# Mixture-of-experts layer on one Trainium2 core: padding at the head of each expert's region, and tiles counted back from its last row

### Which function is being tuned?

```python
x = x + xattn(layernorm(x), ctx, ctx, ...)
h = layernorm(x).reshape(1600, 256)
scores = sigmoid(h @ gate_w.T)                 # 32 experts
# 8 groups of 4 experts; the best 4 groups; of them the best 8 experts
combine = weights of the 8 chosen experts, else 0     # [1600, 32]
routed[t] = sum over chosen e of combine[t, e] * (silu(h[t] @ w_gate[e].T) * (h[t] @ w_up[e].T)) @ w_down[e].T
shared = silu(h @ sh_gate.T) * (h @ sh_up.T) @ sh_down.T
x = x + routed + shared
```

### What does the change do?

Padding now stands at the head of each region, 128 rows at row 2048 e, in one DMA early in SyncE's queue. The sent rows start at row 128 of the region (`dest` is the place + 127 instead of - 1). Tiles are counted back from an expert's last row: the first tile starts at 2048 e + 128 + (count - 128 * tiles), so that it holds the padding that is needed and the last tile ends with the last row. For this the table needs one more row vector, summed up over experts by a third matmul (`step_b`), the count of the expert behind each (`n_two`, from a second count matmul on a view shifted by one expert), and a start value (`first_start`). `padding`, `pads`, `pads_at`, `pads_out` and `base_row` are gone. `late_count` now begins with p = 6, `count(5)` stands at i = 15 and `places(5)` at i = 16 ahead of everything else of that i. SyncE loads the registers of the first 8 tiles before it waits for the padding and the sent rows.

```diff
-        so_far = keep("so_far", [S, NB + 1, NE], BF16)
+        so_far = keep("so_far", [S, NB + 2, NE], BF16)
...
-        late_count = lambda p: 2 * p + 6 >= NB
+        late_count = lambda p: 2 * p + 6 > NB
...
-        def padding(queue, engine, half):
-            for first_one in range(half * NE // 2, (half + 1) * NE // 2, LOADED):
-                for at in registers(engine, pads[0:1, first_one:first_one + LOADED], PAD_ROWS - CAP + T):
-                    queue.dma_start(recs[bass.ds(at, P), :], pad_rec[:]).then_inc(pads_out, 16)
...
             sp.wait_ge(pad_ready, 2)
+            sp.dma_start(recs[0:PAD_ROWS, :].rearrange("(e c) r -> c e r", c=CAP)[0:P],
+                         pad_rec[:].unsqueeze(1).to_broadcast([P, NE, REC])).then_inc(pad_out, 16)
             sp.dma_start(recs[PAD_ROWS:PAD_ROWS + P, :], pad_rec[:]).then_inc(pad_out, 16)
...
             sum_start(NG - 1)
-            sp.wait_ge(pads_at, 1)
-            padding(sp, mybir.EngineType.SP, 0)
             sp.wait_ge(table_ready, 1)
-            sp.wait_ge(pad_out, 16)
-            sp.wait_ge(pads_out, 16 * NE)
-            sp.wait_ge(rows_out, 16 * NB * TOPK)
             for i in range(NT):
...
                     places_of = registers(mybir.EngineType.SP, table[0:1, 0, some], PAD_ROWS)
+                if i == 0:
+                    sp.wait_ge(pad_out, 32)
+                    sp.wait_ge(rows_out, 16 * NB * TOPK)
...
-            pool.memset(so_far[:, 0, :], 0.0).then_inc(numbers_ready, 1)
+            pool.memset(so_far[:, 0::NB + 1, :], 0.0).then_inc(numbers_ready, 1)
...
-                    pool.iota(base_row[:], [[CAP, NE]], base=0, channel_multiplier=0, **any_type).then_inc(numbers_ready, 1)
...
-            a.wait_ge(pads_at, 1)
-            padding(a, mybir.EngineType.Activation, 1)
...
-                v.tensor_scalar(dest[:, two, :], first[:], -1.0, None, ALU.add).then_inc(dest_ready, 1)
+                v.tensor_scalar(dest[:, two, :], first[:], P - 1.0, None, ALU.add).then_inc(dest_ready, 1)
...
-                v.tensor_tensor(pads[:], ps[0:1, 7, 2:2 + NE], base_row[:], ALU.add).then_inc(pads_at, 1)
-                then(v.tensor_copy(n_col[:], ps[0:NE, 7, 0:1]))
-                then(v.tensor_scalar(more[:], tile_rows[:], n_col[:], None, ALU.is_lt))
+                then(v.tensor_copy(n_two[:], ps[0:NE, 7, 0:2]))
+                then(v.tensor_tensor(more[:], tile_rows[:].unsqueeze(1).to_broadcast([NE, 2, MAX_TILES]),
+                                     n_two[:].unsqueeze(2).to_broadcast([NE, 2, MAX_TILES]), ALU.is_lt))
                 with nc.allow_low_precision("counts up to 13"):
                     v.tensor_reduce(tiles_b[:], more[:], AX.X, ALU.add).then_inc(tiles_ready, 1)
+                v.wait_ge(tiles_ready, 1)
+                then(v.scalar_tensor_tensor(short[:], tiles_b[:], -float(P), n_two[:], ALU.mult, ALU.add))
+                then(v.tensor_tensor(step_b[:], short[:, 1:2], short[:, 0:1], ALU.subtract),
+                     v.tensor_scalar(first_start[:], short[0:1, 0:1], float(P), None, ALU.add))
...
-                then(v.tensor_scalar(table[:, 0, 0:NT], place_row[:], float(P), float(PAD_ROWS), ALU.mult, ALU.min))
+                then(v.scalar_tensor_tensor(place_row[:], place_row[:], float(P), ps[0:1, 7, 340:340 + NT], ALU.mult, ALU.add))
+                then(v.tensor_scalar(place_row[:], place_row[:], first_start[:], None, ALU.add))
+                then(v.tensor_scalar(table[:, 0, 0:NT], place_row[:], 1.0, float(PAD_ROWS), ALU.mult, ALU.min))
...
-                if 6 <= i < NB and i % 2 == 0:
+                if 6 <= i <= NB and i % 2 == 0:
                     places((i - 6) // 2)
...
-                if i == NB:
-                    places(NPAIR - 3)
...
                 if late_count(p):
                     t.wait_ge(ot_ready, NB)
+                elif 2 * p + 6 == NB:
+                    t.wait_ge(diff_ready, RG * NB)
...
-                if 5 <= i < NB - 1 and i % 2 == 1:
-                    count((i - 5) // 2)
-                if i == NB:
-                    count(NPAIR - 3)
-                if i > NB and i % 2 == 1:
+                if i >= 5 and i % 2 == 1:
                     count((i - 5) // 2)
...
-            t.matmul(ps[0:1, 7, 2:2 + NE], ones_b[0:S, 0:1], so_far[:, NB, :], start=True, stop=True, skip_group_check=True).then_inc(count_psum, 1)
+            t.matmul(ps[0:NE, 7, 1:2], so_far[:].rearrange("p b e -> p (b e)")[:, NB * NE + 1:(NB + 1) * NE + 1], ones_b[0:S, 0:1],
+                     start=True, stop=True, skip_group_check=True).then_inc(count_psum, 1)
...
+            t.matmul(ps[0:1, 7, 340:340 + NT], step_b[:], past[:], start=True, stop=True, skip_group_check=True)
```

More of the change, by code:

```diff
@@ L104, in block_kernel @@
         base_b = keep("base_b", [S, NE], BF16)
-        base_row = keep("base_row", [1, NE])
         tile_rows = keep("tile_rows", [NE, MAX_TILES])
         tile_no = keep("tile_no", [NE, NT])
-        n_col = keep("n_col", [NE, 1])
-        more = keep("more", [NE, MAX_TILES])
-        tiles_b = keep("tiles_b", [NE, 1], BF16)
+        n_two = keep("n_two", [NE, 2])
+        more = keep("more", [NE, 2, MAX_TILES])
+        tiles_b = keep("tiles_b", [NE, 2], BF16)
+        short = keep("short", [NE, 2])
+        step_b = keep("step_b", [NE, 1], BF16)
+        first_start = keep("first_start", [1, 1])
         ends = keep("ends", [NE, 1])
@@ L113, in block_kernel @@
         place_row = keep("place_row", [1, NT])
-        pads = keep("pads", [1, NE], U32)
         table = keep("table", [1, 3, NT + 1], U32)
@@ L190, in block_kernel @@
         rows_out = sem("rows_out")
-        count_psum = sem("count_psum"); pads_at = sem("pads_at"); tiles_ready = sem("tiles_ready"); ends_psum = sem("ends_psum")
+        count_psum = sem("count_psum"); tiles_ready = sem("tiles_ready"); ends_psum = sem("ends_psum")
         past_ready = sem("past_ready"); table_psum = sem("table_psum"); table_ready = sem("table_ready")
-        pads_out = sem("pads_out")
         wsh_in = sem("wsh_in"); w_early = sem("w_early"); w_middle = sem("w_middle"); w_late = sem("w_late")
@@ L350, in send @@
                 if B == 0:
-                    pool.wait_ge(numbers_ready, 7)
+                    pool.wait_ge(numbers_ready, 6)
                 pool.wait_ge(h1_ready, B + 1)
@@ L648, in tile_table @@
             def tile_table():
-                v.wait_ge(numbers_ready, 6)
+                v.wait_ge(numbers_ready, 5)
                 v.wait_ge(count_psum, 1)
-                v.tensor_tensor(pads[:], ps[0:1, 7, 2:2 + NE], base_row[:], ALU.add).then_inc(pads_at, 1)
-                then(v.tensor_copy(n_col[:], ps[0:NE, 7, 0:1]))
-                then(v.tensor_scalar(more[:], tile_rows[:], n_col[:], None, ALU.is_lt))
+                then(v.tensor_copy(n_two[:], ps[0:NE, 7, 0:2]))
+                then(v.tensor_tensor(more[:], tile_rows[:].unsqueeze(1).to_broadcast([NE, 2, MAX_TILES]),
+                                     n_two[:].unsqueeze(2).to_broadcast([NE, 2, MAX_TILES]), ALU.is_lt))
                 with nc.allow_low_precision("counts up to 13"):
                     v.tensor_reduce(tiles_b[:], more[:], AX.X, ALU.add).then_inc(tiles_ready, 1)
+                v.wait_ge(tiles_ready, 1)
+                then(v.scalar_tensor_tensor(short[:], tiles_b[:], -float(P), n_two[:], ALU.mult, ALU.add))
+                then(v.tensor_tensor(step_b[:], short[:, 1:2], short[:, 0:1], ALU.subtract),
+                     v.tensor_scalar(first_start[:], short[0:1, 0:1], float(P), None, ALU.add))
                 v.wait_ge(ends_psum, 1)
@@ L926, in _ @@
             t.matmul(ps[0:NE, 7, 0:1], so_far[:, NB, :], ones_b[0:S, 0:1], start=True, stop=True, skip_group_check=True)
-            t.matmul(ps[0:1, 7, 2:2 + NE], ones_b[0:S, 0:1], so_far[:, NB, :], start=True, stop=True, skip_group_check=True).then_inc(count_psum, 1)
+            t.matmul(ps[0:NE, 7, 1:2], so_far[:].rearrange("p b e -> p (b e)")[:, NB * NE + 1:(NB + 1) * NE + 1], ones_b[0:S, 0:1],
+                     start=True, stop=True, skip_group_check=True).then_inc(count_psum, 1)
             t.wait_ge(tiles_ready, 1)
-            t.matmul(ps[0:NE, 7, 40:41], tri_b[0:NE, 0:NE], tiles_b[:], start=True, stop=True, skip_group_check=True).then_inc(ends_psum, 1)
+            t.matmul(ps[0:NE, 7, 40:41], tri_b[0:NE, 0:NE], tiles_b[:, 0:1], start=True, stop=True, skip_group_check=True).then_inc(ends_psum, 1)
             t.wait_ge(past_ready, 1)
             t.matmul(ps[0:1, 7, 48:48 + NT], ones_b[0:NE, 0:1], past[:], start=True, stop=True, skip_group_check=True)
-            t.matmul(ps[0:1, 7, 200:200 + NT], tiles_b[:], past[:], start=True, stop=True, skip_group_check=True).then_inc(table_psum, 1)
+            t.matmul(ps[0:1, 7, 340:340 + NT], step_b[:], past[:], start=True, stop=True, skip_group_check=True)
+            t.matmul(ps[0:1, 7, 200:200 + NT], tiles_b[:, 0:1], past[:], start=True, stop=True, skip_group_check=True).then_inc(table_psum, 1)
```

### Where does the old version spend its time?

The page is one execution under the profiler, slowest core; times in us unless marked ns, Lnnn a source line. Parts: engine busy times, 40 slices in busy tenths (PEclk is TensorE's granted clock), DMA queues, the critical chain, the costliest instruction groups (busy, mean ns, idle before and its releaser), DMA issues.

```text
span 589.8 us, 11761 instructions
## 1 busy us (share of the span) xinstructions
PE 452.0 (77%) x3108; PEld 349.5 (59%) x3108; DVE 335.5 (57%) x985; ACT 209.2 (35%) x595; POOL 368.2 (62%) x305
## 2 busy tenths in 40 slices
PE   1987996695695675661369888899899898898864
PEld 1985664474474453331158766687777687686643
DVE  5984798988888853621125554455455455454233
ACT  3453452352352331100025444354444444353101
POOL 7560010477777774677618878788888888877700
PEclk9998697986886868675779999899999999899986
DMA  6377601133333359379437888788888888887695
GB/s 210 93 279 243 221 2 29 43 85 111 86 87 110 86 148 402 129 216 257 119 110 122 149 150 150 139 151 144 146 159 146 152 149 147 153 137 130 72 286 160
DMA packets 69486, 87.13 MB, mean 148 GB/s; under 512 B 10300, under 2 KB 60092, under 8 KB 69424
## 3 DMA queue, kind: packets, MB, share of 16 engines
q0 software_dynamic: 27056, 32.01, 31.9%
q1 hardware_dynamic: 40064, 51.99, 29.6%
q10 hardware_dynamic: 2304, 2.37, 1.4%
HBM read 42.52 MB, written 43.80 MB: 146 GB/s over the span
## 4 chain that ended last, share of the span: by engine, by line
POOL 26%; issue 20%; PE 18%; DMA 18%; DVE 11%; SPq 5%; ACT 1%; DVEq 1%; POOLq 0%
POOL chosen_rows L356 21%; DMA sum<-out_rows,rows 10%; PE ps L958 7%; DMA rows<-chosen_rows 5%; POOL sum L376 3%; SPq L218 3%; PE ps L974 3%; PE ps L950 2%; PE ps L748 2%; DVE xn L510 1%; SPq L303 1%; DMA w_all<-sum 1%; DVE prob L564 1%; POOL rstd L347 1%; DVE nm L555 1%
## 5 line engine op out<-in xcount | busy, mean ns | idle before, releaser
L376 POOL DMA_INDIRECT sum<-out_rows,rows x131 | 202.7, 1547 | 62.9 <-issue 30.0
L356 POOL DMA_INDIRECT chosen_rows<-rec,dest x128 | 127.8, 998 | 48.1 <-issue 41.4
L958 PE MATMUL ps<-w_all,hx 128*128 x524 | 139.4, 390 | 0.0
L696 DVE SCALAR_TENSOR_TENSOR opened_t<-th,ps 128x128 f32<-128x128 f32 x131 | 37.7, 288 | 116.7 <-ACT th L471 116.7
L958 PEld LDWEIGHTS ps<-w_all,hx 128*128 128x128 f32 x524 | 91.8, 196 | 7.8 <-issue 0.4
L974 PE MATMUL ps<-w_all,ax 128*128 x262 | 82.5, 397 | 1.2 <-ACT ax L477 0.9
L950 PE MATMUL ps<-cst,rows 128*128 128x128 f32 x262 | 52.4, 284 | 36.0 <-DMA rows<-chosen_rows 35.4
L467 ACT ACTIVATE hx<-ps 128x256 f32<-128x256 f32 x131 | 50.2, 383 | 39.6 <-PE ps L950 38.6
L950 PEld LDWEIGHTS ps<-cst,rows 128*128 128x128 f32 x262 | 32.8, 145 | 51.4 <-DMA rows<-chosen_rows 42.5
L471 ACT ACTIVATE th<-ps 128x128 f32<-128x128 f32 x131 | 36.3, 277 | 67.8 <-PE ps L958 67.8
L974 PEld LDWEIGHTS ps<-w_all,ax 128*128 128x128 f32 x262 | 47.3, 193 | 17.2 <-issue 11.7
(11 more groups left out here) (147 smaller groups left out, 651.6 us busy)
## 6 DMA issues: line engine op xcount, KB each, us to landing
rows<-chosen_rows SPq DMA_DIRECT2D x131, 144.5 KB, 3.3
w_all<-w_exp SPq DMA_DIRECT2D x6, 1536.0 KB, 11.7
w_all<-sum SPq DMA_DIRECT2D x12, 384.0 KB, 7.2
sum<-pad_rec SPq DMA_DIRECT2D x2, 1600.0 KB
chosen_rows<-pad_rec SPq DMA_DIRECT2D x17, 144.5 KB, 6.5
chosen_rows<-pad_rec ACTq DMA_DIRECT2D x16, 144.5 KB, 5.8
w_all<-w_exp SPq DMA_DIRECT2D x1, 2304.0 KB, 14.2
sum<-out_rows,rows POOLq DMA_INDIRECT x131
```

Of the source, the lines that this page charges most:

```text
L356: pool.indirect_dma_start(out=recs, out_offset=bass.IndirectOffsetOnAxis(ap=dest[:, B, r:r + 1], axis=0), in_=rec[:, B, :], in_offset=None ...
L376: pool.indirect_dma_start(out=sums[n], out_offset=bass.IndirectOffsetOnAxis(ap=rows[:, i % NROW, TOKEN:TOKEN + 1].bitcast(U32), axis=0), i ...
L696: v.scalar_tensor_tensor(opened_t[:, n, :], th[:, n, :], 1.0, ps[:, 2 + n, 0:FI], ALU.add, ALU.mult).then_inc(t_open, 1)
L958: last = t.matmul(ps[:, 2 + i % 2, 0:D].rearrange("p (a n) -> p a n", n=P), hx[:, i % 3, k * P:(k + 1) * P], weights(i)[:, k:2 * KC:2, :], ...
```

### What were the times without the change?

| | us |
|---|---|
| median of 3 runs | 586.34 |
| lowest, highest | 585.54, 595.06 |
| the profiled execution's own time | 591.6 |
| its span, from the first to the last instruction | 589.8 |
| mean granted TensorE clock, as a share of full speed | 0.87 |

### What did the forecast say?

GpSimd's stream of indirect writes was taken to set the time up to the first tile. Terms -6.5 (first hole) and -2.6 (register loads), the others 0, sum to -9.1: 586.34 - 9.1 = 577.2 us, range 572.8 to 583.8.

### Did it help?

The edit saved 1.2% of the run time.

The kernel after took 580.77 us in the median of 4 runs (577.78 to 583.26), the kernel before 586.69 us in 4 runs beside it: ratio 0.988, 95% interval 0.9836 to 0.9924. In a second comparison the ratio was 0.9895 (0.9835 to 0.9954). So the change is worth 1.1 to 1.2%, some 6 to 7 us, and the forecast of 9.1 us was too high by about 2 to 3. In time, 577.2 us was forecast and 580.8 measured.

A forecast was written before the change was run, and what follows sets the result against it.

The forecast's parts named there:

- What bounds the kernel: Up to the first tile: GpSimd's stream of indirect writes, 1.29 us each, sets the time.
- `count(5)` and `places(5)`: GpSimd's wait for `dest` ahead of the 81st write: hole goes, -6.5 us, at least 0.
- Rival C: Turn 16: `places(5)` blocks VectorE, so the first hole stays under another name; -2.6 us only, 583.7; chance 0.10.
- Register loads: SyncE between the last write's landing and the first tile's load: -2.6 us, bounds -2.4 and -2.7.
- Padding off the transition, table longer: Transition to tiles: removing 32 padding DMAs gives 0; the longer table, 1.5 us at most, stays under cover.
- Early padding: One 4.74 MB DMA early in SyncE's queue: 0, bounds 0 and +2 us for late instruction fetches.
- Rival D: Early padding reaches into the sent rows' writes and stalls GpSimd: slower than before, such as 590.9 us; chance 0.05.
- The 3.43 us hole: GpSimd's "issue" gap behind the 93rd write, without a program wait: expected to stay, term 0.
- rival B: Second hole, moved to about 238 us, grows in the burst of expert weights: +3.4 us, 580.6; chance 0.13.
- Rival A: The 3.43 us hole in GpSimd's writes goes as well: -12.5 us in all, 573.8; chance 0.16.
- Tile loop and end: Tiles, paced by GpSimd's 131 additions, keep the gain made ahead: 0, bounds -1 and +1.5 us.
- The sum: Whole kernel: -6.5 - 2.6 = -9.1 us, giving 577.2 us, 1.6% less; forecast's chance 0.56.

The follow-up runs named there:

- second pair: Kernels before and after, both unchanged, run and profiled once more: before 584.78 us, after at ratio 0.9895 (0.9835 to 0.9954).
- padding-four-times kernel: Kernel after plus three more 4.7 MB DMAs behind the padding DMA, into a tensor nobody reads: ratio 0.9896 (0.9835 to 0.9956).

### Why was the prediction right, and where it was off?

*What bounds the kernel.* Right up to the first addition: in the pair profiled first, every saving ahead of the last write, and the one behind it, arrived there.

*`count(5)` and `places(5)`.* Right to the tenth: the 81st write follows its power by 0.22 us. Rival C is out: `dest` was there at 209.66 + 0.17 in the profile of after, 9 us ahead of its use.

*Register loads.* Right: -2.6 by the chain of after, and -3.6 (-1.6 to -5.6) by the runs of that part alone.

*Padding off the transition, table longer.* 0 fits (1.0018 alone, with an interval from -1.1 to +3.2 us).

*Early padding.* The term, 0, was right, its working was not: I had the queue empty at 91 to 100 us, and it was by 86. No run shows the +2 that I allowed for late instruction fetches: with four times the padding the time stayed that of after. The rate of today's padding was taken from a stretch in which it shared the engines; from 46 to 64 us they now moved 307 GB/s, against 228 with zeros and weights alone. The price of 103 GB/s that the Trainium skill ("DMA: Bandwidth & Descriptors", latency and facts) gives for row pitches of 4 and 8 MiB does not hold for this pitch of 2.4 MB: the DMA landed 27.8 us after its issue, with weights ahead of it, which is at least 170 GB/s. Rival D is out by the padding-four-times kernel, which does reach into the stream.

*The 3.43 us hole.* This is the term that was mis-sized. I took 0, with bounds -3.4 and +4; it is +2.1 (5.59 and 5.46 against 3.43 and 3.46). The mechanism of rival B is what happened: the hole comes at a fixed point of the queue, the saving moves that point into the burst of weights, and the wait for what is outstanding is longer there. It was priced at +3.4 and given 0.13. The argument "as the code around it stays" was a poor reason for 0. The row of the five us spoke for more, though it says less than I read from it: all writes issued so far had moved by 227 us and the next began at 227.25, so what was slow is the way from a write's start to its first packet, over 4 us and not 1.8. So the five us without a packet don't show that the writes got no turn beside the weights. Once under way the writes kept their pace under the burst: in after 287 packets of GpSimd's queue moved from 224 to 230 us, 48 a us, and they are issued at 64 in 1.29 us, or 50. Rival A is out: the hole is no coincidence.

*Tile loop and end.* I took 0, with bounds -1 and +1.5 for tiles that start at any row. The profiles say about +2.4 (247.8 against 250.2 us in the mean), outside the bounds, but the first pair does not show it, and it was not tested by itself.

*The sum.* With the hole put right it is -9.1 + 2.1 = -7.0, a ratio of 0.988; with the tile loop's 2.4 as well it is -4.6. The medians say -5.9, and the interval of the ratio, 4.5 to 9.6 us, holds both. The measured 580.8 us lies on rival B's 580.6 and 3.5 us above the forecast. That it hit B's price so closely is luck: the hole grew by 2.1 us and not by 3.4.

*The base.* The sum was made on a profiled execution whose stream started 3.2 to 5.7 us later than in all 12 others (103.8 to 106.3). That did not touch the terms, since each is a difference inside the stream, but the comparison of the two profiles, -8.9 us, looks like a better hit than it was.

### What carries over to other kernels?

A long stream of indirect writes from GpSimd paid once here, when its queue had taken a fixed number of rows; look for an "issue" hole in the middle of a block that has no wait, see what the queue still had outstanding when it began, and keep large loads on the other queues away from that moment. Where a saving moves a stall, price the stall at its new place, not at its old one. And before one profile is compared with another, compare where their first fixed point lies: here two executions of the same program differed by 5.3 us there, nearly as much as the whole change. Compare more than one pair, too: the 3 us that the tile loop took longer in the second pair don't show in the first.

### What did the runs show of the hardware?

- GpSimd's indirect writes stopped once, after about 9,300 rows (between 9,300 and 9,328, if rows alone are the unit), for 3.4 us with no other traffic and 5.5 to 7.1 us inside a burst of weight loads. The number of instructions, of writes or of packets doesn't set the place; that of rows fits (or of bytes, since all rows had 1156).
- The stop ended 2.0 to 2.3 us after the last packet of GpSimd's own queue had moved, with 68 packets outstanding at its start or 224, and with SyncE's weights filling the engines or not.
- Under the burst no packet of GpSimd's queue moved from 226 to 231 us, over 4 us from the start of the write at 227.25, yet GpSimd went on issuing at 1.29 us a write: the delay cost nothing until the hole came.
- TensorE's granted clock from 54 to 70 us was on average 0.57 of 2.4 GHz in one execution and 0.79 to 0.88 in the other twelve (more or less of the stretch at 1.2 GHz), and in that one the stream started 3.2 to 5.7 us later. That the clock was what moved it is only argued: two executions of the same program show both together.
- The power ahead of the 9th write waited 2.0 to 2.4 us in the seven profiles whose granted clock from 94 to 104 us was 0.50 to 0.60, and in none of the six with 0.66 to 0.90 (in two of these six, 8 more writes stood ahead of that power).
